# Decoder layer: order of the query and value splits in the last step of an attention iteration

### What is the reference?

```python
xn = _layernorm(x, ln_gamma, ln_beta)
q = (xn @ w_q).reshape(B, SQ, NUM_HEADS, DIM_HEAD)
kv = context @ w_kv
k, v = jnp.split(kv, 2, axis=-1)
...
scores = jnp.einsum('bqhd,bkhd->bhqk', q * SCALE, k)
attn = jax.nn.softmax(scores, axis=-1)
out = jnp.einsum('bhqk,bkhd->bqhd', attn, v).reshape(B, SQ, INNER)
```

### Which lines change?

In step 7 (`PAIRS - 1`) the calls of ScalarE and VectorE for place 2 (the splits of Q0 and Q1) stand ahead of the split of V01; in every other step the order is as before. TensorE's and GpSimd's instructions are as before, and the last iteration, which places nothing, is as before.

```diff
@@ ScalarE @@
+                    if s == PAIRS - 1:
+                        place(2)
                     if v_here(b, s, more):
                         v_hi_cross(b if s < 6 else b + 1, V_AT[s])
-                    place(2)
+                    if s < PAIRS - 1:
+                        place(2)
                     if more and s == 0:
                         v_hi(b + 1)
```

### What does the profiler show before the change?

One profiled execution on the slowest core, in us unless ns is written; L12 is line 12 of the kernel. 1 busy time (PEld: TensorE's weight loads), 2 busy tenths in 40 slices (PEclk: granted clock), 3 DMA queues, 4 the chain that ended last, 5 costly groups with the idle time before them and its releaser, 6 DMA issues. The chain is left out here.

```text
span 716.2 us, 14309 instructions
## 1 busy us (share of the span) xinstructions
PE 587.8 (82%) x4746; PEld 454.8 (63%) x4746; DVE 477.2 (67%) x903; ACT 408.4 (57%) x995; POOL 267.2 (37%) x297
## 2 busy tenths in 40 slices
PE   4743867899999999999999999998759778899980
PEld 3533656777777777777777777777556464566650
DVE  3895347867877877877877877866737686633332
ACT  2444337577577677677677677664427646643431
POOL 3462014353343343343343344334421741333332
PEclk9865589999999999999999999999866999999995
DMA  8625110210210210210210210311207576333324
GB/s 227 223 99 178 30 47 30 61 42 31 61 41 29 57 43 28 55 45 27 54 47 27 53 48 21 116 53 31 90 33 260 167 246 227 61 61 57 56 30 110
DMA packets 58069, 57.34 MB, mean 80 GB/s; under 512 B 17266, under 2 KB 47218, under 8 KB 58034
## 3 DMA queue, kind: packets, MB, share of 16 engines
q1 hardware_dynamic: 53650, 50.89, 22.9%
q0 software_dynamic: 4384, 5.99, 4.9%
HBM read 46.74 MB, written 10.13 MB: 79 GB/s over the span
## 5 line engine op out<-in xcount | busy, mean ns | idle before, releaser
L653 POOL TENSOR_TENSOR c_rcp<-c_sum,neg_one 112x2 f32<-112x2 f32 x64 | 44.5, 696 | 199.9 <-ACT probs L796 199.9
L657 POOL TENSOR_TENSOR probs<-probs,c_rcp 112x750 f32<-112x750 f32 x64 | 91.9, 1435 | 5.0
L796 ACT ACTIVATE probs<-ps_s,c_neg 112x375 f32<-112x375 f32 x128 | 72.6, 580 | 22.2 <-DVE c_neg L1028 21.7
L688 ACT ACTIVATE kt_hi<-ps_o 128x376 fp32r<-128x376 f32 x64 | 31.8, 497 | 67.6 <-PE ps_o L151 67.6
L1023 DVE SCALAR_TENSOR_TENSOR v_lo<-ps_vx,v_scale,v_hi 125x512 f16<-125x512 f32 x48 | 35.9, 749 | 42.6 <-ACT v_hi L788 42.2
L1661 POOL DMA_INDIRECT moe_sum<-gsh_hi,xs_in x21 | 33.7, 1607 | 80.4 <-ACT gsh_hi L1712 65.1
L1032 DVE SCALAR_TENSOR_TENSOR cpt_lo<-ps_t,cpt_hi 125x672 f16<-125x672 f32 x64 | 54.4, 849 | 12.4 <-ACT cpt_hi L803 12.4
L1028 DVE TENSOR_REDUCE c_neg<-ps_s 112x2 f32<-112x750 f32 x64 | 59.4, 929 | 1.4 <-PE ps_s L151 1.4
L1974 PE MATMUL ps_h<-w_ex,xst_hi 128*128 (+1 forms) x168 | 58.0, 387 | 2.5 <-DVE xst_lo L1751 2.4
L1350 PE MATMUL ps_t<-ident,probs 112*128 112x112 f32 x384 | 49.3, 266 | 8.8 <-DVE cpt_lo L1032 8.5
L149 PE MATMUL ps_o<-ctxt_hi,w_k_lo 128*128 128x376 f32 x128 | 48.8, 382 | 8.7 <-DVE oct_lo L916 7.6
(11 more groups left out here) (313 smaller groups left out, 1799.9 us busy)
## 6 DMA issues: line engine op xcount, KB each, us to landing
chunk<-in_L_ffn_ew_dram SPq DMA_DIRECT2D x24, 512.0 KB, 3.5
spare<-in_L_ffn_ew_dram SPq DMA_DIRECT2D x18, 512.0 KB, 6.1
store<-in_L_ffn_ew_dram SPq DMA_DIRECT2D x6, 512.0 KB, 5.8
ctx_all<-in_ctx_dram SPq DMA_DIRECT2D x2, 1500.0 KB
ctx_raw<-in_ctx_dram SPq DMA_DIRECT2D x8, 375.0 KB
moe_in<-chunk SPq DMA_DIRECT2D x1, 2709.0 KB, 13.5
plain_raw<-in_L_xattn_w_kv_dram SPq DMA_DIRECT2D x2, 1024.0 KB, 15.1
xs_in<-moe_in SPq DMA_DIRECT2D x15, 129.0 KB, 2.0
```

Of the source, the lines that this page charges most:

```text
L653: pool.tensor_tensor(c_rcp[:, s % 2, :], c_sum[:, s % 2, :], neg_one[:, :], ALU.pow).then_inc(sg["c_rcp_ready"], 1)
L657: pool.tensor_tensor(p, p, r, ALU.mult).then_inc(sg["p_normed"], 1)
L796: act.activation(probs[:, s % 2, h, 0:SK], ps_s[0:N, h, 0:SK], ACT.Exp, bias=c_neg[:, s % 2, h:h + 1], accum_out=c_sum[:, s % 2, h:h + 1]) ...
```

### What were the times without the change?

| | before |
|---|---|
| time, median of 3 runs | 724.55 us |
| lowest, highest | 719.53, 729.85 us |
| the profiled execution's own time | 718.07 us |
| its span | 716.2 us |
| granted TensorE clock over the span | 0.922 |
| TensorE matmul busy (PE) | 587.8 us (82%) |
| VectorE busy (DVE) | 477.2 us (67%) |
| ScalarE busy (ACT) | 408.4 us (57%) |
| GpSimd busy (POOL) | 267.2 us (37%) |

### What was expected?

The prediction took the loop as bound by TensorE with short waits between its products. Gains of 0.2 to 0.5 us at each of seven boundaries, likeliest 2.5 us in all, led to 722.0 us, range 716.5 to 727.5 us.

### What happened to the run time?

Change in run time: -0.41%.

| | before | after |
|---|---|---|
| time, median (22 runs each) | 719.62 us | 717.23 us |
| lowest, highest | 715.88, 729.85 us | 714.76, 721.06 us |
| ratio, 95% interval | | 0.9959 (0.9942 to 0.9976) |
| the profiled execution's own time | 718.07 us | 721.06 us |
| its span | 716.2 us | 719.2 us |

The kernel became faster by 0.41% by the ratio, which is 2.95 us of 719.62, with an interval of 1.7 to 4.2 us. The ratio leaves out one slow execution of the kernel before, 729.85 us; the two medians in the table differ by 2.39 us. The step is read from the starts of the query split on VectorE: before, (478.02 - 262.52) / 4 = 53.88 us; after, (481.11 - 267.32) / 4 = 53.45 us.

The account below looks back on a forecast made before the run.

Parts of the forecast that it names:

- The wait that was named: Next iteration's scores on TensorE wait for the low part of the transposed queries: 5.2 us in six iterations, 0.9 us each.
- The size: At the seven boundaries between iterations, 0.2 to 0.5 us gained each: 1.5 to 3.5 us, likeliest 2.5 us, or 0.3%.
- The 0.5: VectorE's query split can start at about 261.95 instead of 262.52, so the next scores start some 0.5 us sooner.
- The loss that was feared: Output split and next maxima on VectorE come 0.1 to 0.3 us later, so TensorE's product behind the scores may wait.
- VectorE's unbroken series: VectorE never idle from value split (261.86) to weight maximum's end (264.98); after the change it begins at 261.95 or later.
- the same few tenths at each of seven boundaries: Strongest opposite case: later output split and maxima cost TensorE 0.3 us net at each of seven boundaries, 2 us: 727 us.

### Why was the prediction right?

**The main cause.** The change lets ScalarE and VectorE split the transposed queries ahead of the value projection in the last step of an iteration. The gain is the earlier start of TensorE at the first scores of the next iteration. They wait for VectorE's split of the transposed queries. With both engines taking the queries ahead of the value projection, that split starts 1.17 us behind the start of the query transposes instead of 1.58, TensorE's wait for it falls from 0.89 to 0.48 us, and the step between iterations from 53.88 to 53.45 us. Six such steps are 2.6 us, and the seventh boundary, into the last iteration, kept nothing. The kernel became faster by 0.41% (interval 0.24 to 0.58%), 2.95 us of 719.62; the medians differ by 2.39 us.

**The wait that was named.** The prediction took the scores' wait for the query split, 5.2 us in six iterations, as what the change acts on. It is: it went to 2.7 us. Where ScalarE alone was put in the new order, the same wait rose to about 2 us each and the kernel to 730.32 us against 720.63; where VectorE alone was, the step fell by 0.23 us. Start of the split and length of the step go together in all three: the start moved by -0.41, +1.26 and -0.23 us with both engines, ScalarE alone and VectorE alone, the step by -0.43, +1.24 and -0.23 us. The Trainium skill, "Perfetto Trace Analysis", Optimization Strategies, advises that where the matmul engine is idle waiting for others, those that block the critical path are what to optimise; the trace agrees, as 0.41 us earlier on VectorE was 0.41 and 0.42 us earlier at TensorE's next two products.

**The size.** The prediction had the scores 0.5 us sooner at full value and 0.2 to 0.5 us after losses, likeliest 2.5 us in all. They came 0.41 us sooner, nothing was lost at six boundaries and everything at the seventh, which is 2.5 us by the traces. The 0.5 was a little too high since it let ScalarE start as soon as half of the transposes' printed time was over (0.47 us in); it started 0.59 us in. That the sum still comes to 2.5 us is luck in part: the prediction took a loss off every boundary alike, where the traces have none at six and the whole gain at one.

**The loss that was feared.** The prediction said that VectorE's unbroken series behind the query splits would end 0.1 to 0.3 us later, and that the next key projection and the next maxima could hold TensorE. The lateness was there, 0.25 us at the output split and 0.24 us at the maxima, and at the first six boundaries it cost nothing: with the weight maximum moved out of that series the step was 53.44 us, against 53.45, and with the output split taken ahead of the value split the key projection started at the same 3.25 us behind the transposes. The mechanism lies close by even there: another 0.19 us of lateness at the maxima lengthened the step by 0.11 us. At the seventh boundary, where TensorE has less work of its own behind the scores, it took the whole gain: the scores after the next maxima started 7.30 us behind the transposes, 7.23 us before the change, and 7.03 us with the weight maximum moved out of the way. So the mechanism of the loss was right, and its price, the same few tenths at each of seven boundaries, is the step of the prediction that failed.

**Where the gain ends.** The remaining 0.48 us of the wait is not to be had from the same place. With the query split cut to 16 of 448 columns (the low parts of the later sequences' queries left out) the wait was gone and the scores started another 0.42 us sooner, but the step fell by only 0.06 us, because the key projection behind them then waited for the output split. With that one moved forward too, TensorE waited for VectorE's next operations and the step was 53.54 us. Three releases of VectorE stand within some tenths of a microsecond of each other at this boundary, and the change shifted the first of them nearly as far as the second allowed.

**The time itself.** 722.0 us was forecast and 717.23 us measured, inside 716.5 to 727.5 but near its low end. The forecast subtracted from a median of three runs, 724.55 us; over 22 runs the kernel before has 719.62 us. These two lie 4.9 us apart, so the distance of 4.8 us is the base's, not the change's.

### What carries over to other kernels?

Where two engines split one result between them in turn, a new order has to be made on both: on ScalarE, the first, alone it cost 1.24 us a step, on both it gave 0.43 us. The worth of an earlier release is capped by the release that comes next at the engine that waits; measure the distance to it from a fixed event on that engine before counting on a wait's whole length. Look at every boundary and not at one: the last had less work behind it and kept nothing of what six others gained. For effects under half a per cent compare the steady step of the loop in stretches of equal clock, since the spans of two single traces can come out in the wrong order, as 719.2 and 716.2 us did here.

### What did the runs show of the hardware?

The granted clock of TensorE moved in places where the program had not changed. Of the 22 executions of the changed kernel the shortest, 714.76 us, had a mean granted clock of 0.929 and the longest, 721.06 us, one of 0.918. In the changed kernel's trace it fell at 108 to 132 us, a stretch whose instructions are those of before:

```profile
108.00:116.00 8.00, 6.56 (x40) 5.83 (x39) 4.38 (x5) 4.31 (x11) 3.27 (x4) 0.80 0.01 2
...
124.00:132.00 8.00, 8.00 (x61) 6.72 (x61) 5.15 (x12) 4.00 (x10) 0.76 (x2) 0.63 0.21 66
```

Shorter falls stand inside the loop. In each of the five traces in which both engines take the queries first (the changed kernel's and those of its four variants), one or two of the six steps between the seven boundaries took 54.9 to 55.1 us, with the clock at 0.97 over 53 or 54 us around them; in the traces of before and of VectorE's order alone no step did. One trace of each kernel can't show whether the new order invites such a fall. The times over 22 executions include whatever it costs.

With ScalarE's order alone the clock fell right behind the boundaries in the three steps that took 58 us and not in the three that took 55.1, although TensorE waited about 2 us at each. The first row below is of the timeline, at 2.15 us of waiting; the others are the stretches at it and behind it, and ahead of them (204 to 212 us) and from 228 us on the clock was 1.00:

```profile
216.24 0.66 PE L149 MATMUL ps_s<-kt_hi,qt_lo 64*112 64x376 f32 x2 [2.15 <-DVE qt_lo L919]
```

```profile
212.00:220.00 8.00, 5.85 (x47) 4.99 (x46) 4.82 (x7) 3.81 (x10) 2.84 (x4) 0.74 0.15 58
220.00:228.00 8.00, 8.00 (x68) 6.62 (x68) 4.21 (x8) 5.97 (x15) 2.13 (x2) 0.83 0.02 8
```

The same scores took 0.66 us there and 0.43 to 0.44 us at full clock, and a step with such a fall took 58.0 us instead of 55.1. The Trainium skill, "TensorE: Matmul & The Clock Gate", Part 1, has two states of the clock, 1.2 and 2.4 GHz, and says that activity releases the throttle; a mean of 0.74 or 0.63 in 8 us is then a mixture of the two levels, which fits the rows, and the fall behind a long wait fits too. Why three boundaries with nearly the same wait kept the full clock stays open, and so does why the clock fell at 108 to 132 us in one trace and not in the other.
